# Image attention of a fused embedding kernel: a new order of the windows stage, tokens formed in PSUM, a tensor-tensor clamp

### What does this kernel compute?

```python
def _L0_tok_ref(features, ln_q_w, ln_q_b, Wq, ln_kv_w, ln_kv_b, Wkv, proj_w, proj_b, conv_stride, num_heads):
    s = conv_stride                                   # 4
    b, c, hh, ww = features.shape                     # 64, 64, 64, 64
    h, w = (hh // s, ww // s)
    hw, n, d = (h * w, s * s, c // num_heads)         # 256, 16, 8
    scale = c ** (-0.5)
    x = features.reshape(b, c, h, s, w, s)
    reduce_feats = x.mean((3, 5)).reshape(b, c, hw).transpose(0, 2, 1)
    unf = x.transpose(0, 1, 2, 4, 3, 5).reshape(b, c, hw, n).transpose(0, 2, 3, 1)
    q = _ln(reduce_feats, ln_q_w, ln_q_b) @ Wq.T
    q = q.reshape(b, hw, num_heads, d).transpose(0, 2, 1, 3)
    kv = _ln(unf, ln_kv_w, ln_kv_b) @ Wkv.T
    kv = kv.reshape(b, hw, n, 2, num_heads, d).transpose(3, 0, 4, 1, 2, 5)
    k, v = (kv[0], kv[1])
    attn = jax.nn.softmax(jnp.einsum('bhpd,bhpnd->bhpn', q * scale, k), axis=-1)
    aggre = jnp.einsum('bhpn,bhpnd->bhpd', attn, v)
    aggre = aggre.transpose(0, 2, 1, 3).reshape(b, hw, c)
    return reduce_feats + aggre @ proj_w.T + proj_b
```

### What does the change do?

The values' first two chunks stay behind the keys, the third is projected before `spread(1, 0)`, and chunks 0 and 1 of the weights are spread at the end of the step that made them, between the keys of the next pair, no longer at the head of the following step. The keys' chunks 2 and 3 are now the first work of a step, and the output projection comes right behind them. Ahead of the projection a new 128x128 matmul over 256 columns puts the window mean (sums times the identity over 16) in the same PSUM columns, the projection adds onto it, and ScalarE writes the tokens from there with the bias; VectorE's token instruction (L980) and the tile `out_b` are gone. The mean of the pixels is formed in the first bank of `p_w`, no longer in `p_stat`, so the sums of squares are spread over the step differently. The orders of ScalarE and GpSimd follow. The clamp at zero is a tensor-tensor maximum with a broadcast column of zeros in place of a tensor-scalar one.

```diff
+             ("center4", 64), ("mask4", 128), ("byte_pos", 1), ("none", 1), ("eps", 1), ("tiny", 1),
+    put("window_mean", np.eye(P) / WIN)
-        out_b = sb("out_b", [P, IMG_T])
...
@@ TensorE
-                    if prev:
-                        pe.wait_ge(s["parts_done"], g)
-                        spread(0, 0)
+                    if cur:
+                        for p in (2, 3):
+                            pe.wait_ge(s["qk_done"], 4 * g + p - 1)
+                            project(p_kv[p % 2], n.wk, u, p, "k_ready")
                     if out:
                         pe.wait_ge(s["reduced"], 4 * (g - 1))
                         pe.wait_ge(s["q_copied"], g + 1 if cur else PAIRS)
-                        wait(pe, s["out_biased"], g - 2)
+                        wait(pe, s["tokens_made"], g - 2)
+                        mm(p_q[:, second_cols], K("window_mean"), sums[:, (u + 2) % 4, :], start=True, stop=True)
                         for par in range(2):
                             for smp in range(2):
                                 last = mm(p_q[...], proj[:, C * par:C * par + C],
-                                          agg[...], start=True, stop=True,
-                                          tile_position=(0, C * smp))
+                                          agg[...], start=False, stop=True,
+                                          tile_position=(0, C * smp), skip_group_check=True)
                         last.then_inc(s["proj_ready"], 1)
-                    if cur:
-                        pe.wait_ge(s["qk_done"], 4 * g + 1)
-                        project(p_kv[0], n.wk, u, 2, "k_ready")
-                    if prev:
-                        spread(0, 1)
-                    if cur:
-                        pe.wait_ge(s["qk_done"], 4 * g + 2)
-                        project(p_kv[1], n.wk, u, 3, "k_ready")
...                     # values 0 and 1, then the scores, unchanged
                     if prev:
-                        spread(1, 0)
+                        pe.wait_ge(s["wv_done"], 4 * (g - 1) + 1)
+                        project(p_kv[0], n.wv, uv, 2, "v_ready")
+                        spread(g - 1, 1, 0)
+                    if nxt:
+                        wait(pe, s["scored"], g + 1)
+                        square_sums(0)
+                    if prev:
+                        spread(g - 1, 1, 1)
...                     # the query's centring, unchanged
-                        # pixel means into p_stat, average, spread(1, 1), values 2, square_sums(0)
                     if prev:
                         pe.wait_ge(s["wv_done"], 4 * (g - 1) + 2)
                         project(p_kv[1], n.wv, uv, 3, "v_ready")
                     if nxt:
-                        pe.wait_ge(s["q_normed"], g + 2)
-                        mm(p_q[:, first_cols], n.wq[:, :], q_norm[:, :], ...).then_inc(s["q_ready"], 1)
+                        wait(pe, s["wide_copied"], 4 * g)
+                        wait(pe, s["mean_sq_done"], g + 1)
+                        for par in range(2):
+                            for p in range(NP):
+                                last = mm(p_w[32 * p:32 * p + 32, 0:CHUNK], mean32[...], window_order(xs[:, un, chunk(p, par)]), ...)
+                        last.then_inc(s["mean_ready"], 1)
+                        pe.wait_ge(s["cent_copied"], g + 2)
+                        mm(p_q[:, second_cols], K("average"), q_square[:, :], ...).then_inc(s["q_var_ready"], 1)
+                        square_sums(1)
                         if prev:
                             pe.wait_ge(s["wv_done"], 4 * (g - 1) + 3)
                         project(p_kv[0], n.wk, un, 0, "k_ready")
-                        square_sums(1)
+                        pe.wait_ge(s["q_normed"], g + 2)
+                        mm(p_q[:, first_cols], n.wq[:, :], q_norm[:, :], ...).then_inc(s["q_ready"], 1)
+                    if cur:
+                        pe.wait_ge(s["parts_done"], g + 1)
+                        if nxt:
+                            pe.wait_ge(s["mean_sq_done"], g + 2)
+                        spread(g, 0, 0)
+                    if nxt:
                         if prev:
                             pe.wait_ge(s["wv_done"], 4 * (g - 1) + 4)
                         project(p_kv[1], n.wk, un, 1, "k_ready")
+                    if cur:
+                        spread(g, 0, 1)
@@ ScalarE, the order of a step before and after
-    widen(0,0), out_b, widen(0,1), square(0), q_cent, q_square, widen(1,0), ex, mean_sq, widen(1,1),
-    Ln and Exp of the query's variance, w_hi, square(1), qs, Ln and Exp of the pixels' variance
+    square(0), tokens, widen(1,0), ex, widen(1,1), q_cent, q_square, square(1), w_hi, mean_sq,
+    Ln and Exp of the query's variance, qs, widen(g,0,0), widen(g,0,1), Ln and Exp of the pixels' variance
-                        A(out_b[:, :], p_q[:, second_cols], ACT.Identity, bias=n.pb[:, :]).then_inc(s["out_biased"], 1)
+                        A(n.tokens[:, 4 * i + u - 2, 0:IMG_T], p_q[:, second_cols], ACT.Identity, bias=n.pb[:, :]).then_inc(s["tokens_made"], 1)
@@ VectorE
-                    if out:
-                        dve.wait_ge(s["out_biased"], g - 1)
-                        V.scalar_tensor_tensor(n.tokens[:, 4 * i + u - 2, 0:IMG_T], sums[:, (u + 2) % 4, :], 1.0 / WIN,
-                                               out_b[:, :], ALU.mult, ALU.add).then_inc(s["token_done"], 1)
-                        V.tensor_scalar(var[:, :], var[:, :], 0.0, None, ALU.max).then_inc(s["var_clamped"], 1)
+                        V.tensor_tensor(var[:, :], var[:, :], K("none").broadcast_to([P, CHUNK]), ALU.max).then_inc(s["var_clamped"], 1)
@@ GpSimd
-                        wait(pool, s["token_done"], g - 2)
+                        wait(pool, s["proj_ready"], g - 2)
...                     # w_lo is made ahead of q_norm, no longer behind it
```

More of the change, by code:

```diff
@@ L79, in _ @@
                 pool.sem_clear(sem)
-F32_PARTS = [("ident", 128), ("center", 128), ("average", 128), ("mean32", 64), ("head32", 64),
-             ("center4", 64), ("mask4", 128), ("byte_pos", 1), ("eps", 1), ("tiny", 1),
+F32_PARTS = [("ident", 128), ("window_mean", 128), ("center", 128), ("average", 128), ("mean32", 64), ("head32", 64),
+             ("center4", 64), ("mask4", 128), ("byte_pos", 1), ("none", 1), ("eps", 1), ("tiny", 1),
              ("pad_place", 1), ("earlier", 36), ("row_no", 6), ("vocab", 1), ("row_of_ones", 128)]
@@ L687, in windows @@
                  "k_ready qk_done scores_ready scored top_done below_done exp_done total_done inv_done ex_rstd_done "
-                 "weight_done hi_done parts_done v_ready wide_ready wide_copied wv_done reduced proj_ready out_biased token_done fill_go")
+                 "weight_done hi_done parts_done v_ready wide_ready wide_copied wv_done reduced proj_ready tokens_made fill_go")
         s = {name: ctx.enter_context(nc.semaphore(name)) for name in names.split()}
@@ L743, in project, with spread @@
                         last.then_inc(s[ready], 1)
-                    def spread(both, smp):
-                        wait(pe, s["wide_copied"], 4 * (g - 1) + 2 * both + smp)
+                    def spread(unit, both, smp):
+                        wait(pe, s["wide_copied"], 4 * unit + 2 * both + smp)
                         for part in (w_hi, w_lo):
@@ L773, in body @@
                                 last = mm(p_q[C * smp:C * smp + C, IMG_T + WH * par:IMG_T + WH * par + WH], proj[:, C * par:C * par + C],
-                                          agg[:, smp, :].rearrange("p (q col row) -> p q row col", q=NP, row=2), start=True, stop=True,
-                                          tile_position=(0, C * smp))
+                                          agg[:, smp, :].rearrange("p (q col row) -> p q row col", q=NP, row=2), start=False, stop=True,
+                                          tile_position=(0, C * smp), skip_group_check=True)
                         last.then_inc(s["proj_ready"], 1)
-                    if cur:
-                        pe.wait_ge(s["qk_done"], 4 * g + 1)
-                        project(p_kv[0], n.wk, u, 2, "k_ready")
-                    if prev:
-                        spread(0, 1)
-                    if cur:
-                        pe.wait_ge(s["qk_done"], 4 * g + 2)
-                        project(p_kv[1], n.wk, u, 3, "k_ready")
                     if prev:
@@ L802, in body @@
                     if prev:
-                        spread(1, 0)
+                        pe.wait_ge(s["wv_done"], 4 * (g - 1) + 1)
[6 more added lines that the diff above has]
+                        spread(g - 1, 1, 1)
                     if nxt:
                         pe.wait_ge(s["sums_done"], g + 2)
-                        wait(pe, s["out_biased"], g - 1)
+                        wait(pe, s["tokens_made"], g - 1)
                         wait(pe, s["q_copied"], g + 1)
@@ L813, in body @@
```

(61 more changed lines are left out.)

### Where does the old version spend its time?

One profiled execution on the slowest core, in us unless ns is written; L12 is line 12 of the kernel. 1 busy time (PEld: TensorE's weight loads), 2 busy tenths in 40 slices (PEclk: granted clock), 3 DMA queues, 4 the chain that ended last, 5 costly groups with the idle time before them and its releaser, 6 DMA issues. The chain is left out here.

```text
span 2016.9 us, 42253 instructions
## 1 busy us (share of the span) xinstructions
PE 1680.1 (83%) x12394; PEld 1007.3 (50%) x12395; DVE 1493.2 (74%) x4270; ACT 1120.3 (56%) x1836; POOL 1061.1 (53%) x1228
## 2 busy tenths in 40 slices
PE   4888748899899899899578988888872899999997
PEld 2555522222222222222156766666751778888886
DVE  5999937989888998898537777767772556666664
ACT  2888845556556555655366666656651344444443
POOL 0000036656656656655003666656666477777776
PEclk9888879999999999999789999999985999999999
DMA  7555711322222322221200000000001322222221
GB/s 166 133 130 128 216 42 42 126 85 97 111 83 83 125 83 97 111 83 43 42 1 5 30 28 30 27 25 29 28 31 35 65 65 61 67 70 71 68 61 31
DMA packets 117622, 143.92 MB, mean 71 GB/s; under 512 B 16462, under 2 KB 103361, under 8 KB 113296
## 3 DMA queue, kind: packets, MB, share of 16 engines
q1 hardware_dynamic: 101136, 123.34, 21.6%
q0 software_dynamic: 16384, 19.37, 3.0%
HBM read 101.69 MB, written 45.09 MB: 73 GB/s over the span
## 5 line engine op out<-in xcount | busy, mean ns | idle before, releaser
L1784 POOL DMA_INDIRECT out_h<-y,x_rows x320 | 315.0, 984 | 140.7 <-issue 93.3
L1013 POOL TENSOR_TENSOR tree<-xs 128x1024 f32<-128x1024 f32 x64 | 155.4, 2428 | 255.0 <-POOLq L75 252.5
L1729 ACT ACTIVATE act<-p_h 128x512 f32<-128x512 f32 x160 | 95.6, 597 | 249.9 <-PE p_h L1687 249.9
L1529 POOL DMA_INDIRECT pages<-rows,place_i x192 | 194.9, 1015 | 67.6 <-issue 67.3
L1761 DVE SCALAR_TENSOR_TENSOR hid<-p_h,x_rows,act 128x128 f32<-128x128 f32 x640 | 180.2, 344 | 37.2 <-ACT act L1729 31.9
L1711 PE MATMUL p_y<-w,hid_t 128*128 x1280 | 177.0, 279 | 20.8 <-issue 19.4
L741 PE MATMUL p_kv<-xs,wk 64*64 64x512 f32 x1024 | 153.0, 668 | 48.4 <-DVE qk L952 48.3
L937 DVE TENSOR_TENSOR w_wide<-p_kv,w_wide 128x1024 f32<-128x1024 f32 x128 | 155.8, 1221 | 37.5 <-ACT w_wide L866 25.6
L1687 PE MATMUL p_h<-w,xt 128*128 x1280 | 169.9, 274 | 12.5 <-DVE hid L1761 9.4
L952 DVE TENSOR_TENSOR qk<-p_kv,qs 128x1024 f32<-128x1024 f32 x128 | 153.3, 1217 | 34.4 <-PE p_kv L741 34.4
L1711 PEld LDWEIGHTS p_y<-w,hid_t 128*128 128x128 f32 x1280 | 155.5, 190 | 38.9 <-issue 38.6
(11 more groups left out here) (288 smaller groups left out, 4079.7 us busy)
## 6 DMA issues: line engine op xcount, KB each, us to landing
xs<-in_x SPq DMA_DIRECT2D x32, 2048.0 KB, 8.1
pages<-pad SPq DMA_DIRECT2D x16, 1320.0 KB, 9.2
x_rows<-pages SPq DMA_DIRECT2D x160, 132.0 KB
out_h<-y,x_rows POOLq DMA_INDIRECT x320, 2.1
ids<-in_ids SPq DMA_DIRECT2D x16, 256.0 KB, 5.4
pos<-in_pos SPq DMA_DIRECT2D x16, 256.0 KB, 3.4
pages<-rows,place_i POOLq DMA_INDIRECT x192, 2.3
raw<-in_w SPq DMA_DIRECT2D x4, 512.0 KB, 8.3
```

Of the source, the lines that this page charges most:

```text
L1013: G.tensor_tensor(tree1[:, :].rearrange("p (y rowx) -> p y rowx", rowx=128), halves[:, rows, 0, :], halves[:, rows, 1, :], ALU.add).then_i ...
L1529: G.indirect_dma_start(out=n.pages, out_offset=bass.IndirectOffsetOnAxis(ap=place_i[:, (u - 8) % 4, r:r + 1], axis=0), in_=rows[:, (u - 8) ...
L1784: nc.gpsimd.indirect_dma_start(out=out_rows, out_offset=bass.IndirectOffsetOnAxis(ap=rows[:, uo, j, ROW_NO:ROW_NO + 1], axis=0), in_=y[:, ...
```

### How long did it take before?

| | before |
|---|---|
| median of three runs | 2019.71 us |
| profiled execution, its own time | 2019.63 us |
| span of the profiled execution | 2016.9 us |
| first to last `agg` sum of the windows stage (L943) | 323.0 to 988.9 us |
| start of one `qk` multiplication to the same one a step later (L952) | 599.86 to 620.76 us |
| PE, DVE, ACT, POOL busy, whole span | 83%, 74%, 56%, 53% |

### What happened to the run time?

New time over old: 0.990, so faster.

| | before | after |
|---|---|---|
| median, timed side by side | 2016.95 us (2012.66 to 2027.62, 4 runs) | 1998.07 us (1997.58 to 1999.32, 4 runs) |
| ratio to before, 95% interval | | 0.990 (0.986 to 0.994) |
| span of the profiled execution | 2016.9 us | 1996.6 us |
| start of the subtraction of the top score (L966), first and last step | 304.05 and 967.96 us | 303.27 and 949.97 us |
| middle one of the 29 step lengths between the first and the last, by L966 | 20.91 us | 20.95 us |

The change saves 19 us, but not by shorter steps: the middle step is as long as before. The two kernels differ in how many steps are long. Before, 13 of the 29 took 21.8 to 22.5 us and the others about 20.87 us; after, none of the 29 took over 21.21 us. The interval of the ratio puts the gain between 0.6% and 1.4%.

What follows compares the result with a forecast made beforehand. TensorE and VectorE were taken to bound the windows stage together, TensorE alone after the change, at 19.45 us a step. Steps of about 20.15 us, 0.75 us less, save 24 us over 32: 1995 us, 8 in 10 between 1973 and 2016.

Steps and rivals of the forecast that it cites:

- a step of the windows stage shorter by 0.75 us: Windows stage: a step falls from 20.9 to about 20.15 us, and 32 of them save 24 us.
- faster by over 1%: Whole kernel: the outcome given a chance of 0.58, against 0.31 for within 1% and 0.11 for slower by over 1%.
- the granted clock, 0.97 to 0.98: Windows stage: the clock at which both engines were read as about 90% busy; no gain was claimed from it.
- The step that failed: VectorE's clamp at zero: as a two-input maximum it was to lose an estimated 0.2 us of its 0.82 us.
- 19.45 us for TensorE's work: TensorE, each step: its own work rises from about 18.8 us through one added matmul of 0.63 us.
- 0.5 us for the query's late end: Query's chain before VectorE's next keys: ends roughly 0.5 us after TensorE's own work would allow.
- VectorE's token instruction: VectorE, each step: the instruction is removed, saving 0.64 us from its start to the next.
- The wait for the first value chunk: VectorE, each step: it should wait about 1.1 us, as projection and new matmul stand between keys and values.
- TensorE as the bound: Windows stage: TensorE becomes the bound, no step under about 19.45 us, so at most 1.45 us a step is gained.
- the 46 us that the prediction had called the most: Windows stage: upper limit of the whole gain, at most 1.45 us a step.
- The query's late chain on ScalarE: Behind the second squaring, then over GpSimd, TensorE and ScalarE again: ends roughly 0.5 us late, before VectorE's next keys.
- The way to the slower side: Late query chain holds the first key product back over 1.5 us; 21.2 us steps, about 2030 us; slower by over 1%: 0.11.

### Why the number was right and the reasons for it were not

The prediction was 1995 us, and the kernel took 1998.07 us. That was to come from a step of the windows stage shorter by 0.75 us, 24 us in 32 steps. It did not happen: the middle step was 20.91 us before and 20.95 us after. The 19 us came from something the prediction gave no term, and that they lie close to the 24 us is luck. The gain beside the kernel before, 0.9%, is also just short of the "faster by over 1%" that was held likeliest.

**The main cause of the gain is TensorE's granted clock.** In the old order TensorE waited about 1.5 us in each step for a key buffer, and in most steps another 0.56 to 0.59 us for a value buffer. Behind the long wait the granted clock fell to 0.50, 1.2 instead of 2.4 GHz, for about 3 us in many steps; 13 of the 29 inner steps (all but the first and the last) took 21.8 to 22.5 us for it instead of 20.87 us, about 17 us in all. In the new order the long wait is 1.13 us, the short one is gone, the granted clock is 1.00 in all the inner steps, and no inner step took over 21.21 us. The 29 inner steps sum to 621.95 us before and 608.41 us after, 13.5 of the 20.3 us by which the spans differ: the 17 us of the clock, less some 3 us by which the new order's ordinary steps are longer. The first step of all gave 2.8 us, and the rest is in smaller pieces at both ends of the stage. The kernel before with two unused matmuls put in its long wait, and nothing else changed, had the clock at 1.00 in all 29 inner steps, ordinary steps as long as before, and took 1999.89 us beside 2021.27 us for the kernel before. That isolates the cause. The prediction had read the granted clock, 0.97 to 0.98, and added nothing for it.

The Trainium skill, "TensorE: Matmul & The Clock Gate", Part 1, says that the throttled clock is the default and activity releases it. The traces show the two levels, 1.00 and 0.50; which is the default, no run here shows. The same page of the Trainium skill, in "A second HAM failure mode: psum-queue depth-cycling", tells of a kernel in which short idles between groups of matmuls were enough to bring the throttle back. The traces agree: here the waits were for a PSUM buffer, about 1.5 us long.

**The step that failed is the clamp.** The prediction took 0.2 us off for it, from 0.82 us, "as a two-input maximum should run like the other two-input work of that size". It cost 1.19 us more instead (2.01 us from start to start). The 0.90 us of before was already more than half a wait: the same instruction took 0.43 us where GpSimd was idle. In the loop it ended 0.28 us after the GpSimd instruction that ran beside it, and that was a sum of 1.27 us. The new orders put the clamp beside the tree sum of 2.36 us. The subtraction of the top score has two SBUF inputs too and takes 0.69 us, but at a time when GpSimd is idle and waits for what comes of it. With the clamp put back to the tensor-scalar form the changed kernel took 1989.11 us and the clamp still 1.83 us; with that form reading PSUM the clamp took 0.69 us and the kernel 1955.82 us. So the clamp's place cost 0.93 us a step beside its 0.90 us of before, and its kind 0.26 us. Of the 42 us between the changed kernel and the fastest one, 9 us came with the kind and 33 us with the operand in PSUM.

The Trainium skill, "SBUF — State Buffer", section "Who interferes with whom", has the rule: a VectorE instruction with two SBUF inputs contends with a GpSimd instruction that reads SBUF, one in a 2-port mode contends with GpSimd as well, and whichever is first holds the shared ports for its whole length. The traces agree: the clamp's end follows GpSimd's by 0.28 us in the tensor-scalar form and by 0.55 us in the tensor-tensor form, GpSimd's next sum takes 1.60 us instead of 1.28 us behind the slower form, and the subtraction with one input in PSUM took 0.68 us beside the same tree sum.

**The rest of the sum, step by step:**

- The sum itself: 19.45 us for TensorE's work and 0.5 us for the query's late end make 19.95 us, not the 20.15 us that the forecast used. What the other 0.2 us stands for is not said; with 19.95 us the forecast would have been about 1989 us.
- VectorE's token instruction, 0.64 us a step: gone as forecast, and eaten by the clamp.
- The wait for the first value chunk behind the projection and the new matmul, forecast 1.1 us: 1.05 us. Without the window-mean matmul it was 0.42 us and the kernel took 1979.59 us.
- TensorE as the bound, no step under about 19.45 us: it never came to bind in the changed kernel, where TensorE still waited 1.13 us a step for VectorE to free the key buffer. With the clamp reading PSUM the step was 19.63 us and TensorE 98% busy. The bound was sized well. That kernel took 65 us less than the kernel before (1955.82 beside 2021.27 us), more than the 46 us that the prediction had called the most, since the clock came on top.
- The query's late chain on ScalarE, forecast to cost 0.5 us: it cost nothing. The query was ready at 603.79 us, and VectorE was held by the clamp until 605.31 us. With the short clamp it was ready at 603.27 us and the clamp ended at 603.37 us.
- The way to the slower side, a late query chain that makes the step 21.2 us: the step did stay long, by the clamp and not by the query, and at 20.95 us instead of 21.2 us.

What stays open: how long a wait, and what around it, the clock bears. With only the short wait of the old kernel filled, its long wait untouched, the clock fell in 6 of 29 steps instead of 13 and the kernel took 2009.06 us beside 2022.76 us. A wait of about 1.5 us was thus sometimes borne and sometimes not, and those of 1.13 us in the changed kernel always were; why, no run here shows. Which of the many reorderings shortened the long wait was not tried one by one.

### What carries over to other kernels?

Before pricing a VectorE instruction by its row, look for the same line where GpSimd is idle: if it is shorter there, the row holds a wait, and a new order can change it. Here either form of the clamp ended only behind GpSimd's longest instruction; with its operand left in PSUM it was 1.4 us shorter and the step 1.3 us. Where TensorE is busy about 90% and step lengths fall into two groups, read the granted clock in stretches of a few us around its longest wait before ascribing a gain to work removed; unused matmuls put in that wait tell at once what the clock is worth.

### What did the runs show of the hardware that was not expected?

- A tensor-scalar maximum of 128x512 in SBUF takes 0.43 us alone and up to 2.5 us at the start of the stage, a tensor-tensor one 0.69 us alone and 2.80 us there, with GpSimd's tree sum running. Read from PSUM, the tensor-scalar one took 0.69 us in all 32 steps, beside GpSimd's tree sum or not: slower than its best from SBUF, faster than the 0.9 us and more that it took from SBUF beside a sum in the loop.
- Two more matmuls of 128x256 in each of the 32 steps made a kernel 1.1% faster (ratio 0.989, 0.987 to 0.991), with nothing else changed.
- The spread of repeated runs does not tell whether the clock falls. The changed kernel (1997.58 to 1999.32 us) and the old one with its long wait filled (1999.44 to 2001.91 us) agreed within 2.5 us and the kernel before spread over 8 us (2018.29 to 2026.64 us). But the old one with its short wait filled, whose clock falls, agreed within 1.7 us (2008.07 to 2009.72 us), and the changed one without the window-mean matmul, whose clock in the stage does not, spread over 6.3 us (1977.26 to 1983.56 us).
